# A six-stage decoder on one core: another order of ScalarE's copies in causal attention, routing from shifted logits, logits spread over a stage's end, and stores waited for by their readers

## The edit

In causal attention ScalarE copies projections 0 and 3 and the second half of the transposed probabilities before the second exponential instead of after it, and TensorE turns the former group's rows (`tail_pe`) after the product with the values instead of before the second half's transposes. In the second cross attention the early logits are issued in four parts over the last steps; in the first they stand at step (10, 1) instead of ahead of the turn at (10, 3). Routing chooses the experts from the shifted logits, and the sum and inverse of the exponentials come in between. A stage other than the last no longer waits for its stores; the first reader of the rows of the next stage does.

```diff
 def all_stored(c, sp):
-    sp.wait_ge(c.y_stored, (c.n0 + NG) * 16 + 16)
+    if c.last:
+        sp.wait_ge(c.y_stored, (c.n0 + NG) * 16 + 16)
+
+def stored_before(c, engine):
+    engine.wait_ge(c.y_stored, (c.n0 + 1) * 16)
...
# causal attention, TensorE
-                if s == TAIL - 1 and half == 1 and former and not c.last:
+                if s == TAIL and half == 1 and former and not c.last:
                     pe.wait_ge(c.yT_copied, g + n0 + 1)
...
                     project_next(0, 3)
-                    if s == TAIL and former:
-                        pe.wait_ge(probsT_copied, g * (2 * S) + 2 * (s - 1) + 2 if before else g * (2 * S) + 2)
-                        tail_pe(c, pe, g - 1 + n0, probsT_bank[1])
                     if before:
                         transpose_probs(g, s - 1, 1, former)
                     project_next(1, 4)
                     if before:
                         times_v(g, s - 1)
+                    if s == TAIL and former:
+                        pe.wait_ge(probsT_copied, g * (2 * S) + 2 * (s - 1) + 4 if before else g * (2 * S) + 2)
+                        tail_pe(c, pe, g - 1 + n0, probsT_bank[1])
                     project_next(5)
...
# causal attention, ScalarE
                         copy_probsT(g, s - 1, 0)
+                    copy_next(0, 3)
+                    if before:
+                        copy_probsT(g, s - 1, 1)
                     if now:
                         exp(g, s, 1)
-                    copy_next(0, 3)
+                    copy_next(1, 4, 5)
                     if s == TAIL and former:
                         tail_act(c, act, g - 1 + n0, probsT_bank[1])
-                    if before:
-                        copy_probsT(g, s - 1, 1)
-                    copy_next(1, 4, 5)
...
# cross attention
+    ROUTED = {(LAST, 1): range(0, c.early)} if tempered else \
+        {(LAST - 1, 1): range(0, 8), (LAST - 1, 2): range(8, 16), (LAST - 1, 3): range(16, 24), (LAST, 1): range(24, c.early)}
...
             def add_bias(n):
                 rows = rows_of(c, n - n0)
+                stored_before(c, pool)
...
-            def early_logits():
+            def early_logits(some):
                 pe.wait_ge(shift_done, B + 1)
-                pe.wait_ge(c.yT_copied, n0 + NG)
-                for b in range(c.early):
+                pe.wait_ge(c.yT_copied, n0 + some[-1] // G + 2)
+                for b in some:
...
-                        if at.k == LAST:
-                            early_logits()
                         tail_pe(c, pe, n, pv_bank)
+                    if (at.k, j) in ROUTED:
+                        early_logits(ROUTED[at.k, j])
...
# Routing.choose; linear_experts' ScalarE also has stored_before(c, act) at the last group
+        def first_of_equal(out):
             dve.tensor_reduce(best[:, :], key[:, :, :], X, ALU.max)
             dve.drain()
             dve.tensor_tensor(out[:, :, :], key[:, :, :], spread(best), ALU.is_equal)
             dve.drain()
...
-        dve.tensor_tensor(self.shifted[:, :, :], logits, spread(best), ALU.subtract).then_inc(self.shift_done, 1)
+        dve.tensor_tensor(shifted[:, :, :], logits, spread(best), ALU.subtract).then_inc(self.shift_done, 1)
+        dve.drain()
+        dve.scalar_tensor_tensor(key[:, :, :], shifted[:, :, :], 0.0, order, ALU.is_equal, ALU.mult)
+        dve.drain()
+        first_of_equal(chosen)
+        dve.scalar_tensor_tensor(left[:, :, :], chosen[:, :, :], -3e38, shifted[:, :, :], ALU.mult, ALU.add)
+        dve.drain()
+        dve.tensor_reduce(best[:, :], left[:, :, :], X, ALU.max)
+        dve.drain()
+        dve.tensor_tensor(key[:, :, :], left[:, :, :], spread(best), ALU.is_equal)
+        dve.drain()
+        dve.tensor_tensor(key[:, :, :], key[:, :, :], order, ALU.mult)
         dve.wait_ge(self.exp_done, 1)
         dve.tensor_reduce(self.total[:, :], probs[:, :, :], X, ALU.add)
         dve.drain()
         dve.reciprocal(self.inverse[:, :], self.total[:, :])
+        first_of_equal(w)
+        dve.tensor_tensor(probs[:, :, :], probs[:, :, :], spread(self.inverse), ALU.mult)
+        dve.tensor_tensor(chosen[:, :, :], chosen[:, :, :], w[:, :, :], ALU.add)
         dve.drain()
-        dve.tensor_tensor(probs[:, :, :], probs[:, :, :], spread(self.inverse), ALU.mult)
-        dve.drain()
-        pick(probs, chosen)
-        dve.scalar_tensor_tensor(left[:, :, :], chosen[:, :, :], -2.0, probs[:, :, :], ALU.mult, ALU.add)
-        dve.drain()
-        pick(left, self.w)
-        dve.tensor_tensor(chosen[:, :, :], chosen[:, :, :], self.w[:, :, :], ALU.add)
-        dve.drain()
-        dve.tensor_tensor(self.w[:, :, :], probs[:, :, :], chosen[:, :, :], ALU.mult)
+        dve.tensor_tensor(w[:, :, :], probs[:, :, :], chosen[:, :, :], ALU.mult)
         dve.drain()
```

More of the change, by code:

```diff
@@ L1111, in spread @@
             return values[:, :].unsqueeze(2).broadcast_to(wide)
-        def pick(values, out):
-            dve.tensor_reduce(best[:, :], values[:, :, :], X, ALU.max)
-            dve.drain()
-            dve.tensor_tensor(key[:, :, :], values[:, :, :], spread(best), ALU.is_equal)
-            dve.drain()
-            dve.tensor_tensor(key[:, :, :], key[:, :, :], order, ALU.mult)
-            dve.drain()
+        def first_of_equal(out):
             dve.tensor_reduce(best[:, :], key[:, :, :], X, ALU.max)
@@ L1124, in pick @@
             dve.drain()
+        shifted, w = self.shifted, self.w
         dve.wait_ge(self.logits_done, 1)
@@ L1232, in scale @@
                     act.wait_ge(c.y_normed, g - 2 + n0 + 1)
+                if j == 0 and g == NG - 1:
+                    stored_before(c, act)
                 act.activation(rows[:, p, j, :], c.x_all[:, b, :], ACT.Identity, bias=bias[:, b:b + 1]).then_inc(biased, 1)
```

## What the kernel has to compute

```python
# stage 0: causal attention, 16 heads of 64
scores = jnp.einsum('bhsq,bhtq->bhst', q, k)
masked = jnp.where(causal, -jnp.inf, scores)
weights = jax.nn.softmax(masked / jnp.sqrt(jnp.float32(dq)), axis=-1)
out = jnp.einsum('bhst,bhtv->bhsv', weights, v)
...
# stage 2: linear experts (8 experts, 2 chosen)
logits = x @ router_w.T
probs = jax.nn.softmax(logits, axis=-1)
topk_vals, topk_idx = jax.lax.top_k(probs, K_TOP)
topk_w = topk_vals / (topk_vals.sum(-1, keepdims=True) + 1e-06)
out = ((combined + remap_bias) * weights).sum(axis=0)
...
# stage 5: gated experts (8 experts, 2 chosen)
scores = jax.nn.softmax(logits.astype(jnp.float32), axis=-1)
top_vals, idx = jax.lax.top_k(scores, K)
...
x = _layernorm(x + _L0_attn_ref(...))    # stage 0, causal attention
x = _layernorm(x + _L0_xattn_ref(...))   # stage 1, cross attention with a learned temperature
x = _layernorm(x + _L0_ffn_ref(...))     # stage 2, linear experts
x = _layernorm(x + _L1_attn_ref(...))    # stage 3, mamba
x = _layernorm(x + _L1_xattn_ref(...))   # stage 4, cross attention
x = _layernorm(x + _L1_ffn_ref(...))     # stage 5, gated experts
```

## The kernel as it stood

| | |
|---|---|
| median of three runs | 2060.69 us |
| profiled execution, its own time | 2059.0 us |
| its span | 2057.2 us |
| busy share: TensorE, VectorE, ScalarE, GpSimd | 83%, 71%, 56%, 49% |

### Its profile

One profiled execution on the slowest core, in us unless ns is written; L12 is line 12 of the kernel. 1 busy time (PEld: TensorE's weight loads), 2 busy tenths in 40 slices (PEclk: granted clock), 3 DMA queues, 4 the chain that ended last, 5 costly groups with the idle time before them and its releaser, 6 DMA issues. The chain is left out here.

```text
span 2057.2 us, 32930 instructions
## 1 busy us (share of the span) xinstructions
PE 1701.2 (83%) x10810; PEld 1042.2 (51%) x10810; DVE 1460.2 (71%) x2147; ACT 1147.0 (56%) x1973; POOL 1003.7 (49%) x846
## 2 busy tenths in 40 slices
PE   6999999999657777776478898888975899889997
PEld 5777777777425555642223333333422566744443
DVE  3555665565499888344349999999995899666665
ACT  3555555555358887735465665566651567534444
POOL 1222222222237666714437777777675567424333
PEclk9999999999858786779789999999988899889999
DMA  4000000000000000000022101221021010000000
GB/s 143 11 12 15 10 15 10 10 15 11 12 7 4 18 8 11 6 11 21 21 83 82 68 29 79 87 87 67 26 87 46 12 39 27 17 1 11 5 10 15
DMA packets 30950, 64.32 MB, mean 31 GB/s; under 512 B 5319, under 2 KB 18068, under 8 KB 26644
## 3 DMA queue, kind: packets, MB, share of 16 engines
q1 hardware_dynamic: 30868, 63.26, 8.4%
HBM read 48.30 MB, written 2.36 MB: 25 GB/s over the span
## 5 line engine op out<-in xcount | busy, mean ns | idle before, releaser
L1769 POOL TENSOR_TENSOR m_state<-m_state,m_c_wide 128x512 f32<-128x512 f32 x256 | 335.1, 1333 | 133.9 <-DVE m_state L2036 133.9
L235 POOL TENSOR_TENSOR probs<-probs,row_inv 128x512 f32<-128x512 f32 x128 | 130.4, 1039 | 387.2 <-DVE row_inv L443 387.2
L2036 DVE TENSOR_TENSOR_SCAN m_state<-m_decay,psum 128x1024 f32<-128x1024 f32 x128 | 292.6, 2286 | 10.8
L1851 PE MATMUL psum<-m_state,w_ident 128*128 128x512 f32 x512 | 258.5, 627 | 9.6 <-POOL m_state L1769 9.1
L432 DVE TENSOR_REDUCE row_max<-psum 128x4 f32<-128x512 f32 x128 | 87.8, 686 | 201.8 <-PE psum L281 201.7
L1964 ACT ACTIVATE m_decay<-m_delta,m_minus_a 128x508 f32<-128x508 f32 x256 | 166.8, 709 | 112.8 <-DVE m_state L2036 76.2
L669 POOL TENSOR_TENSOR s_probs<-s_probs,s_row_inv 128x1232 f32<-128x1232 f32 x64 | 143.8, 2247 | 111.0 <-DVE s_row_inv L1025 110.9
L787 PE MATMUL psum<-w_ident,s_probs 128*77 128x128 f32 x1024 | 172.7, 313 | 25.6 <-POOL s_probs L669 14.4
L920 ACT ACTIVATE s_probsT<-psum 77x512 f32<-77x512 f32 x256 | 143.4, 588 | 58.0 <-PE psum L787 57.0
L787 PEld LDWEIGHTS psum<-w_ident,s_probs 128*77 128x77 f32 x1024 | 131.7, 168 | 77.8 <-issue 32.2
L376 ACT ACTIVATE probs<-probs 128x512 f32<-128x512 f32 x128 | 80.7, 631 | 155.4 <-DVE probs L434 155.4
(11 more groups left out here) (269 smaller groups left out, 3925.3 us busy)
## 6 DMA issues: line engine op xcount, KB each, us to landing
m_c_wide<-m_c_scratch SPq DMA_DIRECT2D x32, 1024.0 KB, 6.2
x_all<-ys SPq DMA_DIRECT2D x40, 256.0 KB, 2.3
ctxTs<-in_ctxT SPq DMA_DIRECT2D x16, 154.0 KB, 2.2
xTs<-in_xT SPq DMA_DIRECT2D x8, 256.0 KB, 2.7
xs<-in_x SPq DMA_DIRECT2D x8, 256.0 KB, 2.8
s_xT<-xT_all SPq DMA_DIRECT2D x8, 256.0 KB, 2.5
out<-ys SPq DMA_DIRECT2D x8, 256.0 KB, 2.3
w_f_w<-in_f_w SPq DMA_DIRECT2D x3, 512.0 KB
```

Source lines behind the costliest of these rows:

```text
L235: pool.tensor_tensor(probs[:, q % 4, :, :], probs[:, q % 4, :, :], row_inv[:, q % 4, :].unsqueeze(2).broadcast_to([P, 4, P]), ALU.mult).th ...
L1769: pool.tensor_tensor(state[:, k % R, i, :], state[:, k % R, i, :], c_wide[:, k // 2 * 2 + i, :], ALU.mult)\
L1851: last = pe.matmul(sum_bank[k % 2][:, :], c.w["ident"][:, :], state[:, k % R, i, :], start=False, stop=(k // 2 == NS // 2 - 1 and i == 1))
L2036: dve.tensor_tensor_scan(state[:, k % R, :, :].rearrange("p i c -> p (i c)"), decay[:, k % RD, :, :].rearrange("p i c -> p (i c)"), drive_ ...
```

## Measured

Run time went down by 2.4%.

The changed kernel takes 2010.55 us (median of four runs, 2005.64 to 2011.41) against 2059.88 us for the kernel before beside it. The ratio is 0.9758, with a 95% interval of 0.9733 to 0.9783: 49.3 us faster. The direction was right, but the time lies 3.5 us under the lower end of the range, and the gain is 1.4 times the 36 us of the sum.

What follows compares the result with a forecast made beforehand. TensorE was taken to set the pace in causal attention, with 35 us of waits as the bound on the gain there. Savings of 29 + 3 + 3 + 1 = 36 us off 2060.7 gave 2025 us, range 2014 to 2040.

Steps and rivals of the forecast that it cites:

- the 36 us of the sum: Whole kernel: the savings counted, 29 + 3 + 3 + 1 = 36 us off 2060.7.
- What bounds the stage: Causal attention, the first stage: TensorE sets the pace, busy at nine tenths at full clock, other engines at three to six.
- The discount from 35 to 29 us: Causal attention: some of the 35 us bound comes back as shorter waits, so 29 us is counted.
- The 35 us themselves: Causal attention: waits of 18.3 us for probability copies, 11.3 us for column copies, about 5 us in the rest.
- the three small terms: Outside causal attention: 3 us for logits before the last stage, 3 us for routing, perhaps 1 us for stores.
- The logits in the drain: End of second cross attention: logits hold TensorE 9.70 us; spreading them saves 3 of 6 us, still delaying the last products.
- the logits ahead of the linear experts: Before the linear experts: logits stay behind the last projection in TensorE's order and save nothing.
- Routing: Routing's VectorE chain loses a 0.48 us wait and two steps of about 0.5 us: 1.5 us, twice, 3 us.
- The stores: Stage ends: stores' landing overlaps the last turn and copy, so dropping the wait gives perhaps 1 us in all.
- The slower side: Delayed exponential and projection copies hold up next step's scores or value products, 0.7 us in 64 steps: 2070 us; chance 0.03.

## Afterwards

### Why the prediction was right in direction and too small

**The main cause.** Causal attention gives 39.6 of the 49 us: with only its two edits the kernel took 2019.04 us against 2058.63. In this stage TensorE sets the pace, and 38.5 us of TensorE's idle time there were waits for two ScalarE copies, 25.4 us in 50 waits for the turned probabilities and 13.1 us in 7 waits for the former group's columns. After the change 3.5 us of them are left, and the stage is 38.5 us shorter in the two traces (529.3 to 490.8 us), 40.4 us with the attention edits alone (488.9 us).

**What bounds the stage: right.** The prediction took TensorE as the bound and the two copies as its waits. (It read the other engines as busy for three to six tenths; that holds for VectorE and ScalarE, while GpSimd is at one or two, which changes nothing.) ScalarE had slack (busy for 172 of 320 us), so only the order of its work mattered. The Trainium skill's page "Perfetto Trace Analysis", section "Optimization Strategy", says to look for the gaps on the engine that bounds a stretch and make what they wait for start sooner; the trace agrees, with 35.0 us of gaps removed and 38.5 us of stage.

**The discount from 35 to 29 us: the step that failed.** The prediction took 35 us of waits as the bound of the gain in causal attention, and then took 6 us off on the thought that some of it would come back as shorter waits. No row supported that. In the changed kernel 35.0 us of the listed waits were gone, and no other wait of TensorE in the stage grew by more than 0.2 us. The probability copy is ready before the projection ahead of the value products has ended, if only just (at 392.92 against 393.09 us in the step shown below). The stage became 38.5 us shorter, and the two attention edits alone gave 39.6 us, where 29 had been counted.

**The 35 us themselves: too low, because a wait was priced at its idle time.** The prediction added up the waits to 460 us, 29.6 us, and put the rest of the stage at 5 us. The rest, to 544 us, held 8.9 us, among it two waits of 2.1 us in steps in which no projection fills the time of the copies. Of the 38.5 us in all, 3.5 us remain after the change, 3.2 of them in such late steps, and the prediction did not set these apart either. The two misses nearly cancel, so that 35 us meets the 35.0 us of listed waits that went away; that is luck. What it lacked is that the stage lost 3.5 us more than the listed waits.

**The error in full.** The gain was 49.3 us and 36 were forecast. Of the 13.3 us between them the discount is 6, the attention edits beyond 35 us are 4.6 (39.6 us measured), and the three small terms are 3.1 (10.1 us measured against 7). These add up to 13.7, within the noise of the runs.

**A removed wait gave a little more than its idle time.** In the six steady groups the kernel before has these waits (105.34 to 493.97 us), and the changed kernel has neither of them:

```profile
PE psum L305 <- ACT probsT L383: 16.1, 41, 0.9
PE psum L292 <- ACT xT_all L132: 11.3, 6, 1.9
```

These are 27.4 us, and the six groups became 29.4 us shorter (388.63 to 359.24 us), 0.04 us more for each of the 47 waits. The first group gave 3.6 us for 3.2 us of listed waits, and the end of the stage 5.4 us for 4.4. The difference is seen where products follow one another. Before, the value products start 1.19 us after the projection ahead of them, with 0.17 us of listed idle:

```profile
388.34 1.02 PE L264 MATMUL psum<-w_a_wv,xTs 128*128 128x512 f32 x2
389.53 1.09 PE L305 MATMUL psum<-probsT,v 128*64 128x128 f32 x16 [0.17 <-ACT probsT L383]
```

and after 0.95 us after it, since they start before its last 0.07 us are over:

```profile
392.07 1.02 PE L270 MATMUL psum<-w_a_wv,xTs 128*128 128x512 f32 x2
393.02 1.09 PE L311 MATMUL psum<-probsT,v 128*64 128x128 f32 x16
```

So that wait cost 0.24 us and not 0.17. This is one pair; that lost overlap makes up the whole of the difference was not shown. The Trainium skill, "Perfetto Trace Analysis", section "Identifying the Most-Contended Engine", warns that pipelined matmuls make busy time a bad measure of how near TensorE is to its roofline; the trace agrees in so far as the distance from start to start gives 0.24 us for this wait, where the listed idle gives 0.17.

**The logits in the drain: right.** For spreading the router's early logits over the last steps of the second cross attention the prediction counted 3 us. From the start of the last row maximum of the second cross attention to the start of the routing reduction it is 31.4 us before (1768.6 to 1799.9) and 28.2 us after (1722.1 to 1750.3), 3.1 us. The delay of the last products that the prediction expected is there, 2.5 us, and the 6.1 us between normalising and turning the last rows became 0.3. In three further kernels with the old logits this stretch was 31.4 to 33.7 us, and with the new logits and causal attention as before it was 28.1 us again, so 3 to 6 us. That the logits ahead of the linear experts would gain nothing was right too: they start 0.3 us after the last projection starts, in both kernels.

**Routing: right.** For choosing the experts from the shifted logits the prediction counted 1.5 us, twice. From the shifted logits to the last operation of the chain it is 11.1 us before and 9.4 after in the linear experts, and 10.5 and 8.6 us in the gated ones: 3.6 us in all.

**The stores: near.** For no longer waiting at a stage's end for its stores the prediction counted 1 us. The next stage's first instruction now follows the copy of the last columns sooner by 0.6 us at three boundaries (after causal attention, the copy starts at 546.64 and the next stage at 548.28 before, at 508.82 and 509.85 after), 1.9 us in all. At the ends of both cross attentions nothing was won: there the distance from this copy to the next stage's first instruction is the same in both kernels (0.87 us at the second). The three small terms come to 8.6 us by the traces and, with causal attention put back as before, measured 10.1 together; the prediction had 7.

**The slower side did not happen.** The strongest way to a slower kernel was that the delayed exponential holds up the next step by 0.7 us in each of 64 steps, which gives 2070 us. The second exponential was in fact delayed: with both attention edits VectorE's row sums wait 52.5 us in all for it. But its result is needed only at the second transposes of the next step; with ScalarE's order changed alone TensorE showed no new wait and the kernel was 32.9 us faster.

### What to carry to other kernels

Where the trace shows one engine bound and named waits on it, read them to the end of the stage, take off those that will stay (here 3.5 of 38.5 us, in steps with nothing to fill the time), and take the rest in full unless a second chain with too little slack can be pointed to. A discount needs a row of its own. The listed idle was a slightly low price here: 35.0 us of it gave 38.5 us. On an in-order engine with slack, work that the bounding engine waits for goes ahead of work that is needed a step later. An early wait can hide a later one in the same step: moving the former group's turn alone removed 13.1 us of waits and brought back 6.9 us as waits for the probability copy. So one edit is not worth the whole wait that it removes, while the savings of both edits, in time, did add up (1.07 and 3.96 against 5.02 us a group).

### What was not expected of the hardware

TensorE's granted clock changes its level at other places in executions of the same code. The kernel with attention as before runs its six steady groups in 388.60 us against 388.63, but the end of the stage, from 493.8 us to its last normalised rows, in 53.4 us against 50.3. The windows from 510 to 550 us, of the kernel before and then of the one with attention as before, the clock being the third number from the end:

```profile
510.00:550.00 40.00, 25.34 (x242) 19.90 (x240) 15.97 (x39) 14.50 (x26) 9.79 (x9) 0.92 0.03 12
```

```profile
510.00:550.00 40.00, 28.29 (x240) 22.20 (x238) 15.96 (x39) 14.47 (x26) 7.84 (x8) 0.87 0.02 6
```

In stretches of 6 us the kernel before shows a granted clock of 1.00 up to 542 us, and the one with attention as before 0.72 from 524 to 530 and from 536 to 542 us. TensorE was busy for only 3.2 to 3.9 us in each of the three stretches from 524 to 542 us of the kernel before. So in the drain of a stage, where TensorE idles between short runs, the clock of 2.4 GHz gave way to 1.2 GHz at different places. The other way round, the changed kernel's trace has the first 16 matmuls of mamba in 8.56 us where the trace before has 10.07, and the next four in 1.93 us where it has 3.60: 3.2 us for the same code. The two traces lie 53.3 us apart, 4 us more than the medians. Besides the terms named so far and these 3.2 us, 2.1 us lie in the second cross attention ahead of its drain and 1.7 us in the gated experts behind their routing; the granted clock is 0.94 against 0.92 in the one and 0.98 against 0.97 in the other, and whether that is the whole cause stays open. A stage's length in one pair of traces is therefore good to about 3 us here, and the steady groups to a tenth of a microsecond.
